# Three of 27 embedding features looked up by products with ones on TensorE instead of gathered; feature rounding on ScalarE

### What is the reference?

```python
e = jnp.stack([tbl_f[ids[:, f]] for f in range(27)], axis=1)   # 512 x 27 x 128
flat_interactions = jnp.einsum('bfd,bgd->bfg', e, e)[:, TRIU_I, TRIU_J]   # 351 pairs
z = concatenate([e.reshape(512, -1), flat_interactions], axis=1)
h = concatenate([z, dense_ctx], axis=1)                # 512 x 3823
h = maximum(h @ W_top1 + b_top1, 0)                    # 512 wide
h = maximum(h @ W_top2 + b_top2, 0)                    # 256 wide
return h @ W_top3
```

### What does the change do?

Features 24 to 26 (group 8, `GX`) are not gathered. Each of their tables (1000 rows) is loaded whole as 125 rows by 8 chunks, and split into two parts as the weights are, in two halves. The ids of a feature are spread over all partitions; for each chunk VectorE compares them with the row numbers, which gives a matrix of ones and zeros (125 x 512). TensorE multiplies each chunk with it twice (rounded part and rest) and sums eight chunks in one PSUM bank; ScalarE copies the result to `looked_up`. One feature is looked up ahead of the first step and the other two over the steps up to the seventh. The rounding of features goes from VectorE to ScalarE. Weights are split two at a step, not three. The order of groups changes, the first tile ends one step earlier, gather slots go from 7 to 6, and the memory for descriptors of dynamic DMA from 8192 to 4096. In the last tile one held feature, not three, is multiplied ahead of the first half of the pair products, and two of its four blocks are stored and loaded through ScalarE's queue.

```diff
-ROW_SLOTS = 7
+ROW_SLOTS = 6
-W_AHEAD = 5
-SCRATCH = 8192
+SCRATCH = 4096
...
+SEQ = tuple(x for i in range(GX // 2) for x in ((0, 2 * i), (0, 2 * i + 1), (1, i)))
+SEQ = SEQ[:-1] + ((0, GX), SEQ[-1]) + tuple((1, g) for g in (4, 5, GX, 6, 7))
+SEQ += tuple((t, g) for t in (2, 3) for g in (0, 1, 2, 3, 4, 5, 6, GX, 7))
+GATHERS = tuple(n for n in range(N) if SEQ[n][1] != GX)
-FIRST_HALF = 3
+FIRST_HALF = 1
...
+SPLITS = (("t", 0), ("t", 1), ("w", 0), ("w", 1), ("w", 2), ("t", 2))
+AT_START = len(SPLITS)
+TURNS = ((0, AT_START),)
+for n_ in range((NA - 3) // 2):
+    more = (("w", 3 + 2 * n_), ("w", 4 + 2 * n_)) + ((("t", 3 + n_ // 2),) if n_ in (1, 3, 5) else ())
+    SPLITS += more
+    TURNS += ((TURNS[-1][1], TURNS[-1][1] + len(more)),)
...
-    return min(GF * n, GF * N - HELD)
+    return min(GF * max(n, 1), GF * N - HELD)
+def built(n):
+    return min(VC + 2 * (n + 2), CHUNKS)
+def looked(n):
+    return min(VC + 2 * (n + 1), CHUNKS)
...
-                for r, (a, e) in enumerate(BLOCKS):
-                    sp.dma_start(scratch[r], dots[:, a:e, :].rearrange("p g i -> p (g i)")).then_inc(dots_stored[r], 16)
...
+                mine = range(NZ) if t < T - 1 else (0, 2)
+                for r in mine:
+                    store_dots(nc.sync, r)
...
+            def split_hi(n):
+                if n >= SPLIT_SLOTS:
+                    act.wait_ge(feature_summed, GF * (n - SPLIT_SLOTS + 1))
+                nc.scalar.activation(emb_hi[:, n % SPLIT_SLOTS, :, :], values(n), ACT.Copy).then_inc(hi_ready, 1)
+            def copy_lookup(c):
+                act.wait_ge(ones_used, VC * (c + 1))
+                nc.scalar.activation(looked_up[:, c, :], look_ps[c][:], ACT.Copy).then_inc(lookup_copied, 1)
...
-                nc.vector.tensor_copy(hi, src).then_inc(hi_ready, 1)
...
+            def build_ones(q):
+                c, k = divmod(q, VC)
+                if k == 0:
+                    dve.wait_ge(ids_spread[c], 16)
+                if q >= HOT_SLOTS:
+                    dve.wait_ge(ones_used, q - HOT_SLOTS + 1)
+                nc.vector.tensor_scalar(out=ones(q), in0=looked_up[0:VP, c, :].bitcast(i32), scalar1=table_row[0:VP, k:k + 1],
+                                        scalar2=None, op0=ALU.is_equal).then_inc(ones_built, 1)
...
+            def look_up(q, low):
+                c, k = divmod(q, VC)
+                half, v = 2 * c + k // (VC // 2), slice(k % (VC // 2) * D, (k % (VC // 2) + 1) * D)
+                if not low:
+                    pe.wait_ge(ones_built, q + 1)
+                pe.wait_ge(w_lo_ready if low else w_hi_ready, DONE["t", half])
+                mm = nc.tensor.matmul(look_ps[c][:], (w_lo if low else w_hi)[0:VP, W0 + half, v], ones(q),
+                                      start=k == 0 and not low, stop=k == VC - 1 and low)
+                if low:
+                    mm.then_inc(ones_used, 1)
...
+            for half in range(2):
+                for low in (False, True):
+                    for q in range(half * VC // 2, (half + 1) * VC // 2):
+                        look_up(q, low)
             pe.wait_ge(ident_ready, 1)
             summed = 0
             for n in range(N):
-                transpose_group(n)
+                if n in GATHERS:
+                    transpose_group(n)
+                for q in range(looked(n - 1), looked(n)):
+                    for low in (False, True):
+                        look_up(q, low)
```

More of the change, by code:

```diff
@@ L11 @@
 G = F // GF
-ROW_SLOTS = 7
+ROW_SLOTS = 6
 TR_BANKS = 3
 W_SLOTS = 5
-W_AHEAD = 5
 SPLIT_SLOTS = 6
 SM_SLOTS = 2
-SCRATCH = 8192
+SCRATCH = 4096
 N = T * G
[L23 to L26, removed]
+GX = G - 1
+V = 1000
+VP = 125
+VC = V // VP
+CHUNKS = GF * VC
+HOT_SLOTS = 12
+SEQ = tuple(x for i in range(GX // 2) for x in ((0, 2 * i), (0, 2 * i + 1), (1, i)))
+SEQ = SEQ[:-1] + ((0, GX), SEQ[-1]) + tuple((1, g) for g in (4, 5, GX, 6, 7))
+SEQ += tuple((t, g) for t in (2, 3) for g in (0, 1, 2, 3, 4, 5, 6, GX, 7))
+FIRST = tuple(min(n for n in range(N) if SEQ[n][0] == t) for t in range(T))
+LAST = tuple(max(n for n in range(N) if SEQ[n][0] == t) for t in range(T))
+GATHERS = tuple(n for n in range(N) if SEQ[n][1] != GX)
 HELD = 11
-FIRST_HALF = 3
+FIRST_HALF = 1
 BETWEEN = 2
@@ L38, with build @@
 ETI = P * F + QUAD - F
+W0 = NA - 2 * GF
+HOT0 = W0 - HOT_SLOTS // 2
+SPLITS = (("t", 0), ("t", 1), ("w", 0), ("w", 1), ("w", 2), ("t", 2))
[5 more added lines that the diff above has]
+    TURNS += ((TURNS[-1][1], TURNS[-1][1] + len(more)),)
+assert sorted(SPLITS) == [("t", i) for i in range(2 * GF)] + [("w", i) for i in range(NA)]
+DONE = {x: i + 1 for i, x in enumerate(SPLITS)}
 assert all(e * (e - a) + r <= P for (a, e), r in zip(BLOCKS, ROW0))
 def features_summed(n):
-    return min(GF * n, GF * N - HELD)
-def build(nc, ids, tables, w1_emb, w1_rest, w2, b2, w3, dense_t, scratch, out):
-    fp32, fp32r, u32 = mybir.dt.float32, mybir.dt.float32r, mybir.dt.uint32
+    return min(GF * max(n, 1), GF * N - HELD)
[3 more added lines that the diff above has]
+    return min(VC + 2 * (n + 1), CHUNKS)
+def build(nc, ids, ids_t, tables, w1_emb, w1_rest, w2, b2, w3, dense_t, scratch, out):
+    fp32, fp32r, u32, i32 = mybir.dt.float32, mybir.dt.float32r, mybir.dt.uint32, mybir.dt.int32
     ACT = mybir.ActivationFunctionType
@@ L82, in build @@
         y = sb("y", [P, T])
-        y_t = sb("y_t", [T, P])
+        y_t = w_raw[0:T, 1, 0:P]
+        looked_up = sb("looked_up", [P, GF, B])
+        table_row = sb("table_row", [P, VC])
         tr_ps = [bank(f"tr_ps{i}") for i in range(TR_BANKS)]
@@ L88, in build @@
         h2_ps = bank("h2_ps")
+        look_ps = (dot_ps[0], dot_ps[1], h2_ps)
         ids_loaded = sem("ids_loaded")
+        ids_spread = [sem(f"ids_spread{c}") for c in range(GF)]
+        rows_numbered = sem("rows_numbered")
+        ones_built = sem("ones_built")
+        ones_used = sem("ones_used")
+        lookup_copied = sem("lookup_copied")
         const_loaded = sem("const_loaded")
@@ L126, in w_turn, with split_home, raw_home, ones @@
         def w_turn(n):
-            return range(0, W_AHEAD) if n < 0 else range(min(W_AHEAD + 3 * n, NA), min(W_AHEAD + 3 * n + 3, NA))
+            return range(*TURNS[n + 1]) if n + 1 < len(TURNS) else range(0)
+        def split_home(i, of):
+            kind, k = SPLITS[i]
+            return of[0:VP, W0 + k, :] if kind == "t" else of[:, k, :]
+        def raw_home(i):
+            return w_raw[0:VP if SPLITS[i][0] == "t" else P, i % W_SLOTS, :]
+        def ones(q):
+            b = q % HOT_SLOTS
+            return (w_hi, w_lo)[b // 6][0:VP, HOT0 + b % 6, :]
+        def values(n):
+            t, g = SEQ[n]
+            if g == GX:
+                return looked_up[:, :, t * P:(t + 1) * P]
+            return tr_ps[GATHERS.index(n) % TR_BANKS][:, 0:GF * P].rearrange("p (f b) -> p f b", f=GF)
         def after(n, k):
             return LAST.index(n - k) if n - k in LAST[:T - 1] else None
+        def store_dots(queue, r):
+            a, e = BLOCKS[r]
+            queue.dma_start(scratch[r], dots[:, a:e, :].rearrange("p g i -> p (g i)")).then_inc(dots_stored[r], 16)
+        def load_block(queue, r):
+            a, e = BLOCKS[r]
+            pairs, w = e * (e - a), (e - a) * QUAD
+            src = bass.AP(tensor=scratch[r].tensor, offset=0, ap=[[QUAD, pairs], [QUAD * w, 4], [1, QUAD]])
+            queue.dma_start(z[ROW0[r]:ROW0[r] + pairs, r, :].rearrange("p (j i) -> p j i", j=4),
+                            src).then_inc(z_loaded[r // 2], 16)
         @block.sync
@@ L141, in load_w @@
                     sp.wait_ge(w_lo_ready, n - W_SLOTS + 1)
[L142 to L145, removed]
-                else:
-                    dst = w_raw[:, n % W_SLOTS, :].rearrange("p (c n) -> p c n", c=2)
-                    src = w2[(n - NW) * 2 * P:(n - NW + 1) * 2 * P, :].rearrange("(c k) n -> k c n", c=2)
+                dst = raw_home(n)
+                kind, k = SPLITS[n]
+                if kind == "t":
+                    half = VC // 2 * D
+                    src = tables[GX * GF + k // 2].rearrange("(p c) d -> p (c d)", p=VP)[:, k % 2 * half:(k % 2 + 1) * half]
+                elif k < F:
+                    src = w1_emb[k * D:(k + 1) * D, :]
+                elif k < NW:
+                    src = w1_rest[(k - F) * P:(k - F + 1) * P, :]
+                else:
+                    dst = dst.rearrange("p (c n) -> p c n", c=2)
+                    src = w2[(k - NW) * 2 * P:(k - NW + 1) * 2 * P, :].rearrange("(c k) n -> k c n", c=2)
                 sp.dma_start(dst, src).then_inc(w_loaded[n % W_SLOTS], 16)
-            for n in range(NA):
+            for n in range(len(SPLITS)):
                 load_w(n)
+                if n in (AT_START - 1, AT_START + 1):
+                    c = 1 + (n > AT_START)
+                    sp.dma_start(looked_up[:, c, :].bitcast(i32), ids_t[GX * GF + c].partition_broadcast(P)).then_inc(ids_spread[c], 16)
```

(105 more changed lines are left out.)

### What does the profiler show before the change?

How to read it: one execution, slowest core, us unless ns; L and a number is a source line. 1 busy time by engine, 2 the same in 40 slices (tenths; PEclk the granted TensorE clock), 3 DMA queues, 4 the chain that set the end, 5 groups by cost and what they waited for, 6 DMA issues and landing times.

```text
span 166.9 us, 3711 instructions
## 1 busy us (share of the span) xinstructions
PE 129.4 (78%) x1570; PEld 100.6 (60%) x1570; DVE 77.6 (46%) x152; ACT 44.2 (26%) x87; POOL 105.2 (63%) x114
## 2 busy tenths in 40 slices
PE   0025976584999679959999989999994997988782
PEld 0014754462676467747778768887782886865551
DVE  1365798498654223442532734554344255520312
ACT  3554566455431111112310205121110132100030
POOL 4777777787777777777777777777777774000000
PEclk9999999999699999999999999999999999999698
DMA  5887679779721222472222732221237221005100
GB/s 115 308 273 220 211 249 284 269 214 266 238 63 47 52 58 51 124 151 52 62 58 83 165 78 51 59 51 47 63 101 165 56 60 47 4 6 138 26 0 0
DMA packets 19425, 19.05 MB, mean 114 GB/s; under 512 B 10829, under 2 KB 13713, under 8 KB 19409
## 3 DMA queue, kind: packets, MB, share of 16 engines
q1 hardware_dynamic: 15952, 11.74, 23.4%
q0 software_dynamic: 3456, 7.08, 16.7%
HBM read 17.04 MB, written 1.77 MB: 113 GB/s over the span
## 4 chain that ended last, share of the span: by engine, by line
PE 39%; POOL 27%; DMA 14%; issue 11%; DVE 5%; SPq 2%; ACT 1%; DVEq 0%; ACTq 0%
POOL rows L189 27%; PE h_ps L341 24%; PE dot_ps L369 8%; DMA z<-scratch_dram 6%; DMA scratch_dram<-dots 4%; PE tr_ps L336 3%; DMA rows<-tbl_dram,idx 3%; PE h_ps L400 2%; SPq L165 2%; DVE dots L270 1%; DMA idx<-ids_dram 1%; DVE z_lo L283 1%; DVE z_hi L281 1%; PE dot_ps L390 1%; DVE emb_hi L255 0%
## 5 line engine op out<-in xcount | busy, mean ns | idle before, releaser
L189 POOL DMA_INDIRECT rows<-tbl_dram,idx x108 | 104.5, 968 | 34.2 <-issue 31.4
L341 PE MATMUL h_ps<-w_hi,emb_hi 128*128 128x512 f32 x108 | 46.8, 433 | 0.0
L255 DVE CAST emb_hi<-tr_ps 128x384 fp32r<-128x384 f32 x36 | 20.1, 558 | 51.7 <-ACT emb_sm L202 51.5
L202 ACT ACTIVATE emb_sm<-tr_ps 128x384 f32<-128x384 f32 x36 | 20.1, 558 | 90.1 <-PE tr_ps L336 90.1
L341 PE MATMUL h_ps<-w_hi,emb_lo 128*128 128x512 f32 x108 | 43.9, 406 | 0.0
L341 PE MATMUL h_ps<-w_lo,emb_hi 128*128 128x512 f32 x108 | 43.4, 402 | 0.0
L336 PE MATMUL tr_ps<-ident,rows 128*128 128x128 f32 x108 | 19.4, 290 | 25.6 <-DMA rows<-tbl_dram,idx 25.6
L336 PEld LDWEIGHTS tr_ps<-ident,rows 128*128 128x128 f32 x108 | 12.9, 145 | 32.7 <-DMA rows<-tbl_dram,idx 20.8
L261 DVE TENSOR_TENSOR w_lo<-w_raw,w_hi 128x512 fp32r<-128x512 f32 x33 | 21.4, 688 | 6.3 <-ACT w_hi L207 6.3
L341 PEld LDWEIGHTS h_ps<-w_hi,emb_lo 128*128 128x128 f32 x108 | 21.0, 194 | 4.9
L341 PEld LDWEIGHTS h_ps<-w_lo,emb_hi 128*128 128x128 f32 x108 | 21.2, 196 | 3.3
(11 more groups left out here) (30 smaller groups left out, 53.3 us busy)
## 6 DMA issues: line engine op xcount, KB each, us to landing
w_raw<-w_emb_dram SPq DMA_DIRECT2D x27, 256.0 KB, 3.7
rows<-tbl_dram,idx POOLq DMA_INDIRECT x108, 2.7
w_raw<-w_rest_dram SPq DMA_DIRECT2D x4, 256.0 KB, 3.8
scratch_dram<-dots SPq DMA_DIRECT2D x4, 176.0 KB, 2.0
w_raw<-w_dram SPq DMA_DIRECT2D x2, 256.0 KB, 3.4
scratch_dram<-dots SPq DMA_DIRECT2D x4, 112.0 KB, 2.3
scratch_dram<-dots SPq DMA_DIRECT2D x4, 80.0 KB, 2.3
scratch_dram<-dots SPq DMA_DIRECT2D x4, 64.0 KB, 2.5
```

Of the source, the lines that this page charges most:

```text
L189: nc.gpsimd.indirect_dma_start(out=rows[:, n % ROW_SLOTS, c, :], out_offset=None, in_=tables[f][:, :], in_offset=bass.IndirectOffsetOnAxis ...
L202: nc.scalar.activation(dst, tr_ps[n % TR_BANKS][:, 0:GF * P].rearrange("p (f b) -> p b f", f=GF), ACT.Copy).then_inc(emb_sm_ready, 1)
L255: nc.vector.tensor_copy(hi, src).then_inc(hi_ready, 1)
L341: return nc.tensor.matmul(h1_ps[t % 2][:], lo if m == 2 else hi, (w_lo if m == 1 else w_hi)[:, w, :], start=start and m == 0, stop=stop an ...
```

### How long did it take before?

| | |
|---|---|
| time, median of 3 | 168.3 us (167.75 to 169.27) |
| the profiled execution | 168.71 us, span 166.9 us |
| TensorE matmul busy | 129.4 us (78%) |
| VectorE, ScalarE busy | 77.6 us (46%), 44.2 us (26%) |
| GpSimd busy | 105.2 us (63%) |
| DMA over the span | 19.05 MB |
| chain that ended last | PE 39%, POOL 27%, DMA 14%, issue 11% |

### What happened to the run time?

Slower: a run takes 4.3% more time than it did.

The changed kernel takes 176.2 us (median of four runs, 174.52 to 178.32) against 168.2 for the kernel before (four runs): a ratio of 1.043, 95% interval 1.034 to 1.053. It is slower, and 17 us above the 159 forecast. Ratios leave disturbed executions out, so they need not be the quotient of the medians. The profiled execution took 174.52 us, span 172.7.

The account below looks back on a forecast made before the run. Gathers were taken to bound the kernel before 59 us, TensorE from 60 to 133. Gains of 2.3 (earlier step), 2.5 (rows, transposes), 3 (end) and 1.5 (earlier pair stage) made 9.3 of 168.3: 159 us, range 155 to 164.5.

Parts of the forecast that it names:

- The fourteenth of the 36 steps: The step whose late gathers kept TensorE waiting until 59.3 us; claimed to start near 57 us, a gain of 2.3 us.
- 2.5 for rows and transposes: Behind the fourteenth step: nothing waits for rows any more, 1.5 us gone, and 1 us of transposes gone.
- TensorE is bound by its own work behind the fourteenth step and waits only for the split pairs: From 60 to 133 us TensorE was taken as the bound, busy 19.93 of 20 us from 100 on.
- Some 1.5 us because one pair stage lies earlier: A term of the sum: some 1.5 us gained because one pair stage lies earlier.
- The lookups go into TensorE's holes: Up to the fourteenth step: 48 lookup products, 11 us at 0.23 each or 20 at 0.43, fill TensorE's idle time.
- the 55.5 that the forecast gave the gathers alone: With one removed group ahead of it, the step that started at 59.3 could start 3.7 us sooner.
- 12 gathers gone, nothing waits for rows behind that step: 12 of 108 gathers removed, 15 us of GpSimd's queue; behind the fourteenth step no row waits, 1.5 us gone.
- About 3 us at the end: Earlier pair products and stores on two queues remove a 2.4 us wait and part of the 4.6 us block of pairs.
- The named way to the other side: Slow lookups, delayed weights and gathers paced by landing lose ten microseconds early, giving 170 us; chance of slower 0.07.

### Why was the prediction wrong?

**Main cause.** The kernel took 176.2 us where 159 was forecast, and two losses of similar size ate the gain. The late one: the split pairs of tiles 1 and 2 reached TensorE too late, and TensorE, having waited, ran on at half clock (1.2 instead of 2.4 GHz). In the changed kernel the stores of the dots of these tiles took 4.50 and 4.85 us instead of 2.44 and 2.47, the waits for the pairs of tiles 0 to 2 were 9.7 us instead of 4.7, and the granted clock behind two of them was 0.58 and 0.64 instead of 1.00, an estimated 4.2 us more. With the pairs of tiles 1 and 2 used one step later, and nothing else changed, the kernel took 170.1 us instead of 176.2, and was level with the kernel before to 1%. The early one is the lookups with all that feeds them: they cost 7.6 us (164.6 us without them, 172.2 with them, in kernels alike but for 58 and 28 small products at TensorE's start), more than the 4.0 us by which the kernel without them is ahead of the kernel before (168.6).

Against the forecast the misses are these. The fourteenth of the 36 steps, up to which the gathers had bound the kernel, was to come 2.3 us sooner and came 5.1 us later. From there to the last step some 4 us were to go (2.5 for rows and transposes, 1.5 for a pair stage that lies earlier), and 4.8 came on top. The end was to be 3 us shorter and was 4.1 shorter.

**"TensorE is bound by its own work behind the fourteenth step and waits only for the split pairs": right, and not followed to its end.** It was taken for granted that this wait would stay as it was. Waits of about 2 us remained for tiles 1 and 2 even where the stores were quick (1.99 and 2.17 us; 0.67 and 2.38 in the kernel before), and half clock followed both. The forecast had no term for the longer waits or for the clock; it is the step that failed most. It also read the 2.4 us wait as that of the last tile: that wait was for tile 2, the last tile's was 1.9 us.

**"Some 1.5 us because one pair stage lies earlier": the other way round.** With the first tile complete a step sooner, its second layer (12 products) also comes a step sooner. In the kernel before it ran from 89.5 to 91.0 us, behind the pair products of tile 1, and covered part of their way to DRAM and back. In the changed kernel it runs from 89.1 us, ahead of pair products that end at 95.0:

```profile
89.51 0.39 PE L400 MATMUL h_ps<-w_hi,h1t_hi 128*128 128x256 f32 x1
...
89.09 0.39 PE L535 MATMUL h_ps<-w_hi,h1t_hi 128*128 128x256 f32 x1
```

(The first row is of the kernel before, the second of the changed kernel.) So about 1.4 us less work covers the chain of tile 1, which agrees with the wait that grew from 0.67 to 1.99 us where the store was quick. That it is this shift alone no run shows.

**The stores that became slow: not foreseen at all.** The traces show packets of some 16 KB in an instruction queue while the kernel runs. The change adds 36 matrix products to TensorE's program, which shifts the places at which these packets are due; two of them now fell into the stores, where one packet held a DMA engine for 1.6 and 2.1 us. When they were moved by 28 small products at the start, the stores took 2.39 and 2.54 us and the ratio to the kernel before went from 1.043 to 1.023. When the packets of the kernel before were moved by 85 semaphore instructions, one of its stores took 4.85 us instead of 2.47, without any lookup in it; there the median time did not rise, which is not explained. The Trainium skill, page "Runtime: NRT & Kernel Launch", section "Instruction fetch mechanics", says that programs are refilled in 16 KiB blocks of 256 instructions and that crossing a block is mostly hidden. The size agrees with the packets here (0.02 MB); mostly hidden the loads were not here, where the ratio fell by 2 points with two of them moved out of the stores. The page "DMA: Bandwidth & Descriptors" of the Trainium skill, section "Queues, rings and completion order", says that a DMA engine changes between queues only at the end of a packet. The two stores of the changed kernel fit that: they lasted 2.1 and 2.4 us longer, not much more than the packets held an engine. The three other slow stores do not fit so well: a packet of 0.9 to 1.0 us went with 1.6 to 2.4 us more of store. That loads and slow stores go together is shown; how a load stretches a store stays open.

**"The lookups go into TensorE's holes": wrong by 7 us.** The forecast put the fourteenth step at 57 us, from 48 us of TensorE's work and a start at 6; it came at 64.4. The first lookup waited until 9.3 us for a table half that took 7.25 us to land, beside the first spreading of ids over all partitions (256 KB) and the ids of the gathers, which landed 3.7 us later than before. Behind it TensorE, VectorE's comparisons and splits, and the table halves (the third took 5.87 us) waited for each other from step to step, and in the profiled execution TensorE ran at half clock from 27 to 31 us. Without the lookups the step came at 56.5 us, a microsecond behind the 55.5 that the forecast gave the gathers alone. Whether the lookups or the late start of the gathers set the pace is not settled: with the gathers started at 3.2 us again the step did not come sooner (65.2 instead of 65.1 us where the lookups were held back to 13.5 us, 65.6 instead of 63.5 where they were not, there with a stretch at half clock), while in three kernels with the late start the chain ran through the gathers, in two of them up to 55 and 56 us. Both paths come with the lookups, and they are of nearly the same length.

**"12 gathers gone, nothing waits for rows behind that step": right.** The waits for rows fell from 25.6 to 3.6 us. But the gathers bound only the first 59 us, and there the lookups, and gathers that start later because of them, took their place.

**"About 3 us at the end": right, a little small.** From the last step's transposes to the end the kernel took 21.0 us instead of 25.1; the wait for the last tile's pairs fell from 1.9 to 0.2 us, and the last block of pairs ran in 3.06 us instead of 4.62.

**The named way to the other side** (lookups at 0.43 us a product, delayed weights, early gathers paced by their landing, 170 us; a chance of 0.07 for slower) had the place of the early loss right. The first eight lookup products did take 0.44 us each, from 9.3 to 12.85 us, and the last four 0.23; the gathers were hardly paced, with 1.01 us of GpSimd each instead of 0.97. It knew nothing of the late loss.

### What carries over to other kernels?

When one producer is sped up or stages are moved, look at the next wait that the consumer will reach sooner: a fixed chain (store, load, split) that is just covered will show, and the half clock behind it can cost nearly as much as the wait (4.2 and 5.0 us more here). When stages move in the order of steps, look at what they covered: here a second layer of 1.4 us left the chain that it had hidden. Work for an engine's holes needs its inputs there at the time of the holes: here the first product waited 9.3 us for a table half, and behind it table loads and comparisons were on the chain from step to step. A change that alters the length of a long program can also move its instruction loads into a transfer on the critical path; look for the instruction queue's packets in the stretch that became slow before blaming the data.

### What did the runs show of the hardware that was not expected?

- An instruction load of some 16 KB inside a store of 432 KB in four parts went with a store of 4.0 to 4.85 us instead of 2.4, in five stores of three kernels. The load's own packet took 0.9 to 2.1 us.
- A semaphore instruction on TensorE that waits for nothing took about 0.11 us: 110 of them at the start of its program let the first product begin at 13.5 us, 230 of them at 26.7 us.
- Half clock did not follow each wait: behind a wait of 2.38 us (kernel before) and of 2.75 us (changed kernel, tile 0) the granted clock was 1.00, behind 1.99 and 2.17 us (loads moved) 0.61. Which waits it follows the runs do not settle.
